# Aggregation engines one batch apart, with side work as pieces between stretches of the loop

### Which function is being tuned?

```python
xn = _layernorm(x, axis=-1)
# graph part: y = segment_sum(edge_weight * xn[src], dst) + eps_weight * xn
# h = relu(batchnorm(y @ w1.T)); y = relu(batchnorm((h @ w2.T) * n_norm)) + xn
# linear attention: k = softmax over nodes; context = k^T v; out = (q context) W_out + b_out
x = x + _L0_gnn_ref(xn, src, dst, edge_weight, deg_isqrt[:, None], ...) + _L0_mix_ref(xn[None], ...)[0]
# later, in the second half: ep = edge_attr_64 @ We + be, and a segment softmax over dst
```

### What does the change do?

- The loop's work is written as functions over batches of 4 items (`BI`). DVE builds the members of batch b+1 before it adds the sums of batch b; PE makes the edge product of batch b+1, 8 blocks, before it sums batch b. The edge features have two half-size buffers and the edge product two banks. Gathers are as before.
- The attention's keys, its weighted sum and the steps to `c0` run after 32, 80 and 128 items of the loop; the flags' halves run after 160 and 208 items.
- The attention's product and its bias (a third matmul of one row) are made in the loop, five tiles at a time at items 208, 240, 272, 304 and 336, and added to `x` there.
- `acc` starts as `eps * xn`, not as zero. The weights of `stage_gnn0` are loaded during the aggregation.
- In `stage_gnn0` the turning of tiles alternates with the first product, the row of norms is made after that product, and its copies to SBUF are DVE's. Four banks serve the turning back.

```diff
+        zsum = sums[:, 0, :]
...
+        KEYS_AT, ZSUM_AT, C0_AT = 2, 5, 8
+        FLAGS_AT, FLAGS_OUT_AT = (10, 13), (11, 14)
+        MIX_AT = (13, 15, 17, 19, 21, NI // UI)
+        MIX_TILES = NT // (len(MIX_AT) - 1)
...
             @block.scalar
+                def items(first_i, end_i):
+                    for i in range(first_i, end_i):
+                        for u in range(UI):
+                            hold(act, gathered[u], 16 * SUBS * i + 16 * SUBS, act_ticks)
+                            for k in range(SUBS):
+                                q = u * SUBS + k
+                                act.activation(rows[:, q, 0:D], rows[:, q, 0:D], ACT.Copy,
+                                               scale=sh.weight_of[:, bass.ds((UI * i + u) * SUBS + k, 1)]
+                                               ).then_inc(weighted, 1)
+                            if u % BI == BI - 1:
+                                b = (UI * i + u) // BI
+                                n, p = b // 2 % 2, b % 2
+                                act.wait_ge(edge_ready, b + 1)
+                                act.wait_ge(ep_out[n], 16 * (b // 4) + 16)
+                                act.activation(ep[:, n, p * HE:(p + 1) * HE], edge[:, p, 0:HE], ACT.Copy
+                                               ).then_inc(ep_ready, 1)
...
+                items(0, KEYS_AT)
...
+                items(KEYS_AT, ZSUM_AT)
...
+                items(ZSUM_AT, FLAGS_OUT_AT[0])
+                act.wait_ge(flags_ready, 1)
+                act.dma_start(flags_half(0), flags[:, :, :, :, :].rearrange("p b k n e -> p b (k n e)")
+                              ).then_inc(flags_out, 16)
+                items(FLAGS_OUT_AT[0], FLAGS_OUT_AT[1])
+                act.wait_ge(flags_ready, 3)
+                act.dma_start(flags_half(1), flags[:, :, :, :, :].rearrange("p b k n e -> p b (k n e)")
+                              ).then_inc(flags_out, 16)
+                act.dma_start(sh.steps_d, steps[:, :]).then_inc(flags_out, 16)
+                items(FLAGS_OUT_AT[1], NI // UI)
...
             @block.vector
+                def members(b):
+                    for c in range(BI * b * SUBS, BI * (b + 1) * SUBS):
+                        dve.tensor_scalar(member[:, c % (2 * BI * SUBS), :], sh.lane[:, :], sh.lane_of[:, c:c + 1], None,
+                                          ALU.is_equal).then_inc(member_ready, 1)
+
+                def add_sums(b):
+                    _, tiles = nc.values_load_multi_w_load_instructions(
+                        sh.tile_id[0:1, BI * b:BI * (b + 1)], engines=(mybir.EngineType.DVE,), min_val=0, max_val=NT - 1)
+                    for n, t in enumerate(tiles):
+                        dve.wait_ge(summed, WI + BI * b + n + 1)
+                        a = sh.acc_rows[:, bass.ds(t, 1), 0:W].rearrange("p a w -> p (a w)")
+                        dve.tensor_tensor(a, a, sums[:, n, 0:W], ALU.add).then_inc(added, 1)
+                        dve.drain()
+
+                def items(first_i, end_i):
+                    for b in range(UI // BI * first_i, UI // BI * end_i):
+                        if b + 1 < NBAT:
+                            members(b + 1)
+                        add_sums(b)
+
...
+                dve.wait_ge(eps_in, 16)
+                dve.tensor_scalar(sh.acc_rows[:, :, 0:D], sh.xn[:, :, :], eps_s[:, 0:1], None, ALU.mult)
                 dve.memset(kt[:, N:NP], 0.0).then_inc(exp_ready, 1)
                 dve.memset(heads[:, :], 0.0)
+                dve.drain()
+                members(0)
+                items(0, KEYS_AT)
...
+                items(KEYS_AT, ZSUM_AT)
...
-                for i in range(0, NI // UI):
-                    for v in range(0, UI, 4):
-                        for u in range(v, v + 4):
-                            dve.wait_ge(summed, UI * i + (u + 1))
-                            for k in range(SUBS):
-                                dve.tensor_scalar(member[:, u % WI * SUBS + k, :], sh.lane[:, :],
-                                                  sh.lane_of[:, bass.ds((UI * i + u) * SUBS + k, 1)], None,
-                                                  ALU.is_equal).then_inc(member_ready, 1)
-                        for u in range(v, v + 4):
-                            t = dve.value_load(sh.tile_id[0:1, bass.ds(UI * i + u, 1)], min_val=0, max_val=NT - 1)
-                            dve.wait_ge(summed, UI * i + (u + 1 + WI))
-                            a = sh.acc_rows[:, bass.ds(t, 1), 0:W].rearrange("p a w -> p (a w)")
-                            dve.tensor_tensor(a, a, sums[:, u % 4, 0:W], ALU.add).then_inc(added, 1)
-                            dve.drain()
+                dve.tensor_copy(sh.c0[:, :, :].rearrange("p k f -> p (k f)"), small[:, 1, :]).then_inc(dve_small, 1)
+                items(C0_AT, FLAGS_AT[0])
+
+                dve.wait_ge(keys_in, 112)
+                half_flags(0)
+                items(FLAGS_AT[0], FLAGS_AT[1])
+                dve.wait_ge(flags_out, 16)
+                half_flags(1)
...
+                for n in range(len(MIX_AT) - 1):
+                    for t in range(MIX_TILES * n, MIX_TILES * (n + 1)):
+                        w = min(P, N - t * P)
+                        dve.wait_ge(mixed, t + 1)
+                        dve.tensor_tensor(sh.x[0:w, t, :], sh.x[0:w, t, :], keys[0:w, t % 2, 0:D], ALU.add
+                                          ).then_inc(mix_added, 1)
+                    items(MIX_AT[n], MIX_AT[n + 1])
...
             @block.tensor
+                def edges(b):
+                    p = b % 2
+                    pe.wait_ge(feats_in[p], 16 * (b // 2) + 16)
+                    if b >= 2:
+                        pe.wait_ge(ep_ready, b - 1)
+                    for c in range(WS // 2):
+                        last = pe.matmul(edge[:, p, c * DH:(c + 1) * DH], feats[:, p, c * P:(c + 1) * P],
+                                         we_s[:, :], start=True, stop=True)
+                    last.then_inc(edge_ready, 1)
+
+                def sum_items(b):
+                    for j in range(BI * b, BI * (b + 1)):
+                        pe.wait_ge(added, j + 1)
+                        for c in range(j * SUBS, (j + 1) * SUBS):
+                            pe.wait_ge(weighted, c + 1)
+                            pe.wait_ge(member_ready, c + 1)
+                            last = pe.matmul(sums[:, j % 4, 0:W], member[:, c % (2 * BI * SUBS), :], rows[:, c % NB, :],
+                                             start=(c % SUBS == 0), stop=(c % SUBS == SUBS - 1))
+                        last.then_inc(summed, 1)
+
+                def items(first_i, end_i):
+                    for b in range(UI // BI * first_i, UI // BI * end_i):
+                        if b + 1 < NBAT:
+                            edges(b + 1)
+                        sum_items(b)
+
                 pe.sem_inc(summed, WI)
-                pe.wait_ge(mix_loaded, 64)
+                pe.wait_ge(loaded, 34)
+                edges(0)
+                items(0, KEYS_AT)
...
+                items(KEYS_AT, ZSUM_AT)
...
+                items(ZSUM_AT, C0_AT)
...
+                items(C0_AT, MIX_AT[0])
+
+                pe.wait_ge(dve_small, 5)
+                for n in range(len(MIX_AT) - 1):
+                    for t in range(MIX_TILES * n, MIX_TILES * (n + 1)):
+                        if t >= 2:
+                            pe.wait_ge(mix_added, t - 1)
+                        for k in range(KB):
+                            pe.matmul(keys[:, t % 2, 0:D], sh.xt[:, k, t * P:(t + 1) * P], sh.c0[:, k, :],
+                                      start=(k == 0), stop=False)
+                        pe.matmul(keys[:, t % 2, 0:D], sh.ones[0:1, :], b_row[:, :], start=False, stop=True
+                                  ).then_inc(mixed, 1)
+                    items(MIX_AT[n], MIX_AT[n + 1])
...
@@ stage_gnn0 @@
             @block.tensor
+                turn(0)
+                pe.wait_ge(sh.gnn0_in, 16 * 6)
+                for g in range(NG):
+                    if g + 1 < NG:
+                        turn(g + 1)
+                    pe.wait_ge(turn_kept, tiles_of(g)[-1] + 1)
+                    product(0, g, yt)
+                pe.wait_ge(norm_ready, 1)
+                pe.wait_ge(turn_kept, NT)
+                for g in range(4):
+                    norms(g)
+                for g in range(NG):
+                    pe.wait_ge(relu[0], KB * (g + 1))
+                    product(1, g, ht)
+                    if 1 <= g and g + 3 < NG:
+                        pe.wait_ge(row_kept, g)
+                        norms(g + 3)
+                pe.wait_ge(row_kept, NG)
                 for t in range(NT):
                     w = min(P, N - t * P)
-                    pe.wait_ge(mix_added, KB * (t // 4 + 1))
-                    if t >= 2:
-                        pe.wait_ge(back_added, t - 1)
+                    pe.wait_ge(relu[1], KB * (t // 4 + 1))
```

(128 more changed lines are left out.)

198 lines of the change are left out of this document (76 added, 122 removed).

### What did one profiled run look like?

How to read it: one execution, slowest core, us unless ns; L and a number is a source line. 1 busy time by engine, 2 the same in 40 slices (tenths; PEclk the granted TensorE clock), 3 DMA queues, 4 the chain that set the end, 5 groups by cost and what they waited for, 6 DMA issues and landing times. The chain is left out here.

```text
span 3805.0 us, 51796 instructions
## 1 busy us (share of the span) xinstructions
PE 3125.3 (82%) x13410; PEld 2451.8 (64%) x13410; DVE 2173.0 (57%) x4821; ACT 1686.2 (44%) x3858; POOL 1889.9 (50%) x1845
## 2 busy tenths in 40 slices
PE   2777777777877769959959999999999999659798
PEld 1566666666664468736537777777777777436565
DVE  6333333333334530046459999899999999653515
ACT  1433333333334212224246776666676766332423
POOL 2577777777773025411026666666666666130010
PEclk9777777777778779979969999999999999779899
DMA  5455555555551136752037777777777777300000
GB/s 138 121 146 144 139 146 145 140 144 146 143 140 39 35 105 216 214 178 84 17 128 220 218 219 218 210 219 224 217 219 218 219 214 223 121 24 1 6 20 34
DMA packets 341517, 547.28 MB, mean 144 GB/s; under 512 B 170239, under 2 KB 221699, under 8 KB 337621
## 3 DMA queue, kind: packets, MB, share of 16 engines
q0 software_dynamic: 113216, 348.74, 32.6%
q1 hardware_dynamic: 220801, 185.13, 17.2%
q10 hardware_dynamic: 7236, 10.35, 0.8%
HBM read 493.32 MB, written 51.90 MB: 143 GB/s over the span
## 5 line engine op out<-in xcount | busy, mean ns | idle before, releaser
L2751 POOL DMA_INDIRECT store<-kv_d,src_of x832 | 871.6, 1048 | 415.5 <-issue 241.5
L802 POOL DMA_INDIRECT agg_rows<-xn_d,src_of x832 | 800.6, 962 | 294.3 <-issue 232.4
L827 ACT ACTIVATE agg_rows<-agg_rows,weight_of 128x256 f32<-128x256 f32 x832 | 368.1, 499 | 621.3 <-DMA agg_rows<-xn_d,src_of 619.6
L972 PE MATMUL agg_sums<-agg_rows,agg_member 128*128 128x257 f32 x1664 | 500.5, 466 | 84.8 <-DVE agg_member L903 72.8
L910 DVE TENSOR_TENSOR acc<-acc,agg_sums 128x257 f32 x416 | 176.1, 423 | 664.8 <-PE agg_sums L972 609.4
L972 PEld LDWEIGHTS agg_sums<-agg_rows,agg_member 128*128 128x128 f32 x1664 | 388.7, 240 | 179.0 <-DVE acc L910 104.3
L2775 PE MATMUL flash_query<-q,flash_mem_t 128*128 x1664 | 411.1, 391 | 47.1 <-DVE store L2980 39.6
L964 PE MATMUL agg_edge<-agg_we,agg_feats 65*128 65x32 f32 x1664 | 313.7, 364 | 140.6 <-DMA agg_feats<-in_ef_t_dram 140.6
L2788 PE MATMUL flash_sums<-store,flash_member 128*128 128x264 f32 x1664 | 424.0, 388 | 2.2 <-DVE store L3045 2.2
L964 PEld LDWEIGHTS agg_edge<-agg_we,agg_feats 65*128 65x128 f32 x1664 | 307.9, 289 | 160.0 <-DMA agg_feats<-in_ef_t_dram 159.6
L2775 PEld LDWEIGHTS flash_query<-q,flash_mem_t 128*128 128x128 f32 x1664 | 311.8, 192 | 99.3 <-issue 53.3
(11 more groups left out here) (466 smaller groups left out, 4533.4 us busy)
## 6 DMA issues: line engine op xcount, KB each, us to landing
moe_w<-in_L_ffn_W_dram SPq DMA_DIRECT2D x64, 512.0 KB
agg_feats<-in_ef_t_dram SPq DMA_DIRECT2D x52, 512.0 KB, 7.0
flash_goal<-goal_d SPq DMA_DIRECT2D x52, 512.0 KB, 4.6
agg_rows<-xn_d,src_of POOLq DMA_INDIRECT x832, 2.8
ep_d<-agg_ep SPq DMA_DIRECT2D x52, 256.0 KB
store<-kv_d,src_of POOLq DMA_INDIRECT x832, 4.1
flash_ep<-ep_d SPq DMA_DIRECT2D x416, 32.0 KB
flash_flags<-flags_d SPq DMA_DIRECT2D x416, 32.0 KB
```

Source lines behind the costliest of these rows:

```text
L802: pool.indirect_dma_start(rows[:, q, 0:D], None, sh.xn_d, bass.IndirectOffsetOnAxis(ap=sh.src_of[:, c:c + 1], axis=0)).then_inc(gathered[u ...
L827: act.activation(rows[:, q, 0:D], rows[:, q, 0:D], ACT.Copy, scale=sh.weight_of[:, bass.ds((UI * i + u) * SUBS + k, 1)]).then_inc(weighted, 1)
L972: last = pe.matmul(sums[:, u % 4, 0:W], member[:, u % WI * SUBS + k, :], rows[:, q, :], start=(k == 0), stop=(k == SUBS - 1))
L2751: pool.indirect_dma_start(ring[:, s, :], None, sh.kv_d, bass.IndirectOffsetOnAxis(ap=sh.src_of[:, c:c + 1], axis=0)).then_inc(gathered[p][ ...
```

### How long did it take before?

| what | us |
|---|---|
| median of three runs (lowest to highest) | 3799.98 (3799.98 to 3802.63) |
| the profiled execution's own time | 3806.75 |
| its span in the trace | 3805.0 |
| first gather of the aggregation starts | 80.66 |
| last gather starts | 1158.77 |
| last addition of a sum to `acc` starts | 1169.34 |
| last addition of `stage_gnn0` starts | 1285.62 |

### What was predicted before the run?

GpSimd's gathers were taken to bound the loop, while after it everything lies on the path. Gains of about 28 us in the loop and 32 in the stage sum to 60, giving 3740 us, range 3722 to 3766.

### Faster or slower?

Change in run time: -1.7%.

The changed kernel takes 3734.06 us, median of 8 runs (3729.81 to 3737.58), against 3799.98 us: 66 us less, ratio 0.9825 (95% interval 0.9814 to 0.9836). The profiled execution's span is 3739.4 us. The forecast was 3740 us, in a range of 3722 to 3766.

The account below looks back on a forecast made before the run.

Parts of the forecast that it names:

- The gathers bind the loop; faster sums buy nothing: In the steady loop, GpSimd's gathers at 1.26 us each set the pace; faster sums buy almost nothing.
- The stop of 25 us goes: In the loop, the 25.62 us gather stop with all 16 places full goes, less its usual 0.30: 25 us gained.
- 4 us more from small waits on sums: In the loop, perhaps 4 us more gained from gathers' small waits on sums not yet made.
- 3 us from the last batch, whose members are ready early: At the loop's end, 3 us gained because the last batch's members are ready early.
- 4 us lost since pieces hold the sums up for 20 to 35 us: In the loop, 4 us taken back: each piece holds up sums 20 to 35 us; places hold 40 us of gathers.
- The head of the stage gains 18 us: After the loop, the first product starts after four tiles; turning the rest adds about 9 us inside it; some 18 us gained.
- The late norm row costs 4 us: In the stage after the loop, making and copying the norm row later costs 4 us.
- The tail gains 18 us by the product's going: Second coefficients to last addition: 32 us falls to 14 us without the attention's product, so 18 us gained.
- The product is near 35 us of TensorE's work: The attention's product, near 35 us, moves under the loop's gathers, where PE is busy 662 of 840 us.
- The way to a slower kernel, a fall of the clock from 0.75 to 0.58: In the loop, denser PE loses clock, sums bind, and time is near 3840 us; chance of slower 0.04.

### Why was the prediction right?

The kernel took 3734.06 us against 3799.98, where 3740 was forecast. The main cause is one thing in two places: work was taken off stretches where the rest of the kernel waited for it, and put under GpSimd's gathers, which set the loop's pace and left TensorE and VectorE room. In the loop the gathers no longer stop 25.3 us for the attention's chain and the edge flags ahead of it; after it the stage (from the loop's last addition to the next stage's first row) is 39.6 us shorter, 77.8 us against 117.5. By the traces, putting single parts back cost 18.8 us for the chain ahead of the loop (at the loop's end), and in the stage 18.1 for the attention's product, 11.9 for the parameter loads and the eps term, and 6.0 for the old order: 54.8 of the 66 us if they are simply added. The edge flags' 6 us, the last batch's 3 and the last additions' 3.5 were not tried by themselves. Below, the head runs from the loop's last addition to the first batch norm's coefficients, the middle to the second's, the tail to the next stage. Step by step:

- **The gathers bind the loop; faster sums buy nothing.** Right. A gather takes 0.96 us and has 0.30 us ahead of it, before and after. With the one-batch-apart order of the engines alone undone the kernel took 3731.69 us against 3734.06. GpSimd's row in the loop is gathers and nothing else, at a DMA share of only 0.54 to 0.57. The Trainium skill names this as one form of being DMA-bound (Perfetto Trace Analysis, What "DMA-bound" means): the issuing track is full of DMA slices, and a slice is the making of descriptors, not the transfer. The trace agrees in that the DMA engines had room while the issuing row had none but the 0.30 us ahead of each gather.
- **The stop of 25 us goes.** Right. It is gone, and with the chain alone put back ahead of the loop a stop of 19.3 us returned and the kernel took 3754.12 us. The other 6 us, by subtraction, are the edge flags: without them in front VectorE's maximum over the keys started 5.5 us earlier, at 103.21 us against 108.67.
- **4 us more from small waits on sums.** This step failed. The waits were the ordinary gap of 0.30 us under another releaser's name; both kernels have 0.305 us per gather. From first to last gather the gain was 23.1 us, 2.2 less than the stop: the gathers took 802.8 us together against 800.6.
- **3 us from the last batch, whose members are ready early.** The size was right, 3.2 us (10.57 to 7.34), the reason not: with the one-batch-apart order undone, members built only in their own batch, this stretch was 6.28 us. The kernel before enters its last items behind an edge product of 16 blocks whose features came late (7.04 us from 1150.23, after 4.19 us of idle time), which fits, but it was not tried by itself.
- **4 us lost since pieces hold the sums up for 20 to 35 us.** This step failed too: nothing was lost. The two longest holds seen were the keys' piece, 164.6 to 183.0 us, 18.4 us, and the weighted sum, 287.4 to 307.6, 20.2 us, against 40 us of gathers in the places; a batch of four items then took 5.3 us where its gathers take 10.1. That this miss and that of the small waits are of equal size and cancelled is luck.
- **The head of the stage gains 18 us.** It gained 20.9, and both terms behind the 18 were mis-sized. The first product started 30.1 us after the loop's last addition in the kernel before (1199.48 less 1169.34), not 29, and starts 4.9 us after it now: 25.2 us earlier, where 27 were implied. Turning the other tiles inside the product added 4.3 us (26.8 us from its start to the coefficients against 22.4), not 9. With the loads and the eps term alone put back the head was 13.5 us longer, 1.6 of it with a lower granted clock (the stage 11.9), with the old order alone 9.0 (the stage 6.0).
- **The late norm row costs 4 us.** It cost 2.1, in the middle; with the old order alone the middle was 2.9 us shorter.
- **The tail gains 18 us by the product's going.** It gained 20.9. Putting the product back alone (3749.01 us) made the tail 18.4 us longer, 1.7 of it with a lower granted clock than the product had in the kernel before (0.92 against 1.00). The rest is mostly the 25 last additions: 12.5 us were reckoned for them, as they took in the kernel before (12.55), and they took 9.03, with four banks in place of two. The banks were not tried by themselves.
- **The product is near 35 us of TensorE's work.** It was 51.9 us, 17 more than forecast, and more than twice the 21.7 us of its old form behind the second product: 19.1 us of it are the bias as a matmul of its own, and the granted clock was about 0.77 in the loop against 1.00 in the old place. It cost nothing that could be seen where it stands, as it lies under the gathers.
- **The way to a slower kernel, a fall of the clock from 0.75 to 0.58.** It did not come: 0.77 in the loop with TensorE 6% busier.

The terms then sum to 23.1 + 3.2 + 0.3 (the first gather started that much earlier) = 26.6 in the loop, and 20.9 - 2.1 + 20.9, which is 39.6 before rounding, in the stage: 66 us where 60 were forecast. The mechanism was right in both places. That the sum came within 6 us owes something to misses of opposite sign, two in the loop (+4 and -4) and two in the head.

### What carries over to other kernels?

Find the engine that sets a loop's pace, and how many of its steps fit in the buffers between it and the others: here 40 us of gathers. Side work in pieces shorter than that (the longest held the sums up for 20 us) cost nothing that could be seen in this loop, while in the serial stage behind it the product alone cost 18 us; it may even grow on the way, as the product did from 21.7 to 51.9 us. The whole chain in one piece ahead of the sums was too long: no place came free until 139.6 us, 60 us after the gathers began, and they stopped for 19.3 us beyond the usual gap. An idle time named after a partner is a loss only if it is longer than the gap that stands there anyway: here 0.30 us, whoever was named.

### What did the runs show of the hardware?

In this trace a matmul with one row of weights took as long as one with 128. Groups by line in the changed kernel, window of 80 to 1,140 us, the attention's product and its bias:

```profile
L1059 PE MATMUL agg_keys<-c,store 128*128 128x256 f32 x100 | 32.8, 458 | 1.8 <-DVE store L970 1.8
L1061 PE MATMUL agg_keys<-agg_mix_b,ones 1*128 1x256 f32 x50 | 19.1, 464 | 0.0
```

The bias row took 464 ns a record against 458 for the full product, so it was over a third of the product's 51.9 us. The Trainium skill says the same of a narrower case (TensorE: Matmul & The Clock Gate, Why this matters for your kernels): a single matmul with K=32 takes the time of one with K=128. The trace agrees, down to one row.

The same 32 records of the norm row took 5.46 us in the changed kernel and 3.84 us in the run with the loads and eps term put back, in both after 2.19 us of idle time. Their stretches, in that order, one row for each kernel (start and end, length, busy time and count of PE, PEld, DVE, ACT and POOL, then the granted clock, the DMA share and GB/s):

```profile
1175.70:1181.30 5.60, 5.52 (x33) 5.50 (x34) 1.22 (x6) 4.81 (x7) 0.00 (x0) 0.70 0.00 0
```

```profile
1187.30:1191.30 4.00, 3.94 (x33) 3.87 (x34) 1.20 (x6) 3.23 (x5) 0.00 (x0) 1.00 0.00 0
```

The granted clock was 0.70 here and 1.00 there: a mean between the levels of 1.2 and 2.4 GHz in the first, the upper level throughout in the second. So the clock alone moved 1.6 us of this stage from one kernel to the other, which is the 1.6 us by which the middle was shorter in that run (30.39 against 32.01). In the head it went the other way. The first eight records of the first product took 4.21 us in the changed kernel and 5.82 in that run:

```profile
1147.60:1151.70 4.10, 4.10 (x10) 1.82 (x9) 0.69 (x1) 1.24 (x3) 4.10 (x2) 0.84 0.00 0
```

```profile
1157.60:1163.20 5.60, 5.60 (x10) 2.31 (x9) 5.60 (x4) 1.21 (x3) 1.38 (x1) 0.60 0.00 0
```

The granted clock was 0.84 and 0.60. The two shifts of 1.6 us cancel, so the 11.9 us by which the stage was longer in that run are not the clock's.

The unchanged code behind the stage took between 2508 and 2519 us in seven traces. That scatter is as large as several of the differences at issue here, so those were read from the stretch where the change acts.
